# Cross-attention row maxima in key pieces of 512, 512, 512 and 65; outputs copied by ScalarE and multiplied by GpSimd

## What was changed

The 1601 keys of the maxima are cut into three pieces of 512 and a tail of 65. The tails of a head's four query tiles go into one bank and are reduced by one instruction, so that a round has 52 units and every step four. ACT copies the transposed output from PSUM to a new tile, `out_sb`; DVE takes the reciprocal from there, one step later than before, and POOL does the multiplication ahead of its addition. The moments of the first twelve tiles are taken together in step 2 of the last round, and ACT's square root for them comes one step later.

```diff
 QT = BANK // P
 ROUNDS = QB * GROUPS
 STEPS = KT
-CHUNKS = 4
-NMAX = QT * HG * CHUNKS
+WIDE = S2 // BANK
+CHUNKS = WIDE + 1
+TAIL = S2 - WIDE * BANK
+NMAX = HG * (QT * WIDE + 1)
 OUT_STEP = 2
 FEATS_STEP = STEPS - 7
 FINISH_STEP = STEPS - 5
...
 MB = 4
 
 
-def chunk(c):
-
-    edges = [0] + [S2 - (S2 // CHUNKS) * (CHUNKS - 1 - i) for i in range(CHUNKS)]
-    return slice(edges[c], edges[c + 1])
-
-
 def max_units():
 
-    lower = [(2 * pair, t, c) for pair in range(HG // 2) for t in range(QT) for c in range(CHUNKS)]
-    upper = [(2 * pair + 1, t, c) for pair in range(HG // 2) for t in range(QT) for c in range(CHUNKS)]
-    light = (OUT_STEP + STEPS - 1 - FINISH_STEP) % STEPS
-    slots, odd = [], False
-    for k in range(STEPS):
-        halves = [upper, lower, upper, lower]
-        if k != light:
-            halves.append(lower if odd else upper)
-            odd = not odd
-        slots.append([half.pop(0) for half in halves])
+    lower, upper = ([(2 * pair + half, t, c) for pair in range(HG // 2) for t, c in [(t, c) for t in range(QT) for c in range(WIDE)] + [(None, WIDE)]]
+                    for half in range(2))
+    slots = [[half.pop(0) for half in (upper, lower, upper, lower)] for k in range(STEPS)]
     assert not lower and not upper
     return slots
 
...
         for r in range(ROUNDS):
             for k in range(STEPS):
                 target, js = units_of(r, k)
-                for j in js[:HG]:
+                for j in js:
                     use("max", target, j)
                 event = event_of(r, k)
                 if event:
                     use(*event)
-                for j in js[HG:]:
-                    use("max", target, j)
         self.place["out", ROUNDS - 1, 0] = self.place["out", ROUNDS - 2, 0] + MB
 
     def bank(self, kind, r, j=0):
...
     with ExitStack() as st:
         q_feats = [sb(st, f"q_feats{g}", [P, HG // 2, BANK], FP16) for g in range(GROUPS)]
         probs = [sb(st, f"xprobs{i}", [P, HG, BANK]) for i in range(2)]
-        part_max = [sb(st, f"part_max{i}", [P, QT * HG, CHUNKS]) for i in range(2)]
+        part_max = [sb(st, f"part_max{i}", [P, QT, HG, CHUNKS]) for i in range(2)]
         neg_max = sb(st, "xneg_max", [P, QT * HG])
         shift = sb(st, "shift", [P, QT * HG])
         max_tok = sb(st, "max_tok", [P, QT, 2, 2, HG // 2], FP16)
         max_rows = sb(st, "max_rows", [2 * HG, BANK], FP16)
         outT = sb(st, "outT", [P, BANK])
+        out_sb = sb(st, "out_sb", [P, BANK])
         total_inv = sb(st, "xtotal_inv", [P, QT, HG])
         normal = sb(st, "normal", [P, QT, HG, W])
         s_ps = [ps(st, f"xs_ps{i}", [P, BANK]) for i in range(SB)]
...
         out_full = sem("out_full")
         out_read = sem("out_read")
         total_ready = sem("total_ready")
+        normal_ready = sem("normal_ready")
         x2_ready = sem("x2_ready")
         freed = {"max": max_read, "feats": feats_read, "rows": rows_read, "out": out_read}
         block = st.enter_context(nc.Block())
...
             def residual(r):
 
                 qb, g = divmod(r, GROUPS)
+                view = out_sb[:].rearrange("p (t h w) -> p t h w", t=QT, h=HG)
+                pool.wait_ge(total_ready, r + 1)
                 pool.wait_ge(out_read, r + 1)
+                nc.gpsimd.tensor_tensor(normal[:], view[:, :, :, 0:W], total_inv[:].rearrange("p t (h a) -> p t h a", a=1).to_broadcast([P, QT, HG, W]),
+                                        ALU.mult).then_inc(normal_ready, 1)
+                pool.wait_ge(normal_ready, r + 1)
                 heads = x_sb[:, qb * QT:(qb + 1) * QT, g * HG * W:(g + 1) * HG * W]
                 nc.gpsimd.tensor_tensor(heads, heads, normal[:].rearrange("p t h w -> p t (h w)"), ALU.add).then_inc(x2_ready, 1)
 
...
                 if r:
                     act.wait_ge(out_full, r)
                 nc.scalar.activation(outT[:], o_ps[:], ACT.Copy).then_inc(out_copied, 1)
+
+            def out_rows(r):
+
+                act.wait_ge(out_full, r + 1)
+                if r:
+                    act.wait_ge(x2_ready, r)
+                nc.scalar.activation(out_sb[:], m_ps[ring.bank("out", r)][:], ACT.Copy).then_inc(out_read, 1)
 
             feats(0)
             feats(1)
...
                                              scale=1.0 / GAIN).then_inc(exps_done, 1)
                     if k == 0 and r:
                         copy_out(r - 1)
+                    if k == OUT_STEP and r:
+                        out_rows(r - 1)
                     if k == FEATS_STEP and r + 2 < ROUNDS:
                         feats(r + 2)
                     if k == MAX_STEP and r + 1 < ROUNDS:
                         rows(r + 1)
-                    if r == ROUNDS - 1 and k == EARLY_STEP + 1:
+                    if r == ROUNDS - 1 and k == EARLY_STEP + 2:
                         quantiser.roots(act, range(EARLY * QT), 1)
             copy_out(ROUNDS - 1)
+            out_rows(ROUNDS - 1)
             preload(ACT.Sqrt)
 
         @block.vector
...
             def maxes(js, r):
                 for j in js:
                     h, t, c = FLAT[j]
-                    cols = chunk(c)
+                    bank, parts = m_ps[ring.bank("max", r, j)], part_max[r % 2]
                     dve.wait_ge(max_mm, r * NMAX + j + 1)
                     if j == 0 and r >= 2:
                         dve.wait_ge(neg_ready, r - 1)
-                    nc.vector.tensor_reduce(part_max[r % 2][:, t * HG + h, c:c + 1], m_ps[ring.bank("max", r, j)][:, 0:cols.stop - cols.start], AX.X,
-                                            ALU.max).then_inc(max_read, 1)
+                    if c < WIDE:
+                        nc.vector.tensor_reduce(parts[:, t, h, c:c + 1], bank[:], AX.X, ALU.max).then_inc(max_read, 1)
+                    else:
+                        nc.vector.tensor_reduce(parts[:, :, h, c], bank[:, 0:QT * TAIL].rearrange("p (t n) -> p t n", t=QT), AX.X, ALU.max).then_inc(max_read, 1)
 
             def finish_max(r):
 
                 dve.wait_ge(max_read, (r + 1) * NMAX)
                 if r:
                     dve.wait_ge(shift_ready, r)
-                nc.vector.tensor_reduce(neg_max[:], part_max[r % 2][:], AX.X, ALU.max, negate=True).then_inc(neg_ready, 1)
-
-            def residual(r):
-
-                view = m_ps[ring.bank("out", r)][:].rearrange("p (t h w) -> p t h w", t=QT, h=HG)
-                dve.wait_ge(out_full, r + 1)
+                nc.vector.tensor_reduce(neg_max[:], part_max[r % 2][:].rearrange("p t h c -> p (t h) c"), AX.X, ALU.max, negate=True).then_inc(neg_ready, 1)
+
+            def inverse(r):
+
+                view = out_sb[:].rearrange("p (t h w) -> p t h w", t=QT, h=HG)
+                dve.wait_ge(out_read, r + 1)
+                if r:
+                    dve.wait_ge(normal_ready, r)
                 nc.vector.reciprocal(total_inv[:], view[:, :, :, W]).then_inc(total_ready, 1)
-                dve.wait_ge(total_ready, r + 1)
-                if r:
-                    dve.wait_ge(x2_ready, r)
-                nc.vector.tensor_tensor(normal[:], view[:, :, :, 0:W], total_inv[:].rearrange("p t (h a) -> p t h a", a=1).to_broadcast([P, QT, HG, W]),
-                                        ALU.mult).then_inc(out_read, 1)
 
             def moments(tile, r):
 
...
                 for k in range(STEPS):
                     target, js = units_of(r, k)
                     maxes(js, target)
-                    if k == OUT_STEP and r:
-                        residual(r - 1)
-                    t = k - OUT_STEP - 2
-                    if r and r % GROUPS == 0 and 0 <= t < QT:
-                        moments((r // GROUPS - 1) * QT + t, r)
+                    if k == OUT_STEP + 1 and r:
+                        inverse(r - 1)
+                    if r == ROUNDS - 1 and k == EARLY_STEP - 1:
+                        for tile in range(EARLY * QT):
+                            moments(tile, EARLY * GROUPS)
                     if k == FINISH_STEP and r + 1 < ROUNDS:
                         finish_max(r + 1)
                     if r == ROUNDS - 1 and k == EARLY_STEP:
...
                         dve.wait_ge(quantiser.std_ready, 1)
                         for b in range(EARLY):
                             quantiser.normalise(dve, b, splits.q_all[:, b * QT:(b + 1) * QT, :])
-            residual(ROUNDS - 1)
+            inverse(ROUNDS - 1)
             for t in range(QT):
                 moments((QB - 1) * QT + t, ROUNDS)
 
...
 
                 for j in js:
                     h, t, c = FLAT[j]
-                    cols = chunk(c)
                     half = slice(h % 2 * HALF_ROWS, h % 2 * HALF_ROWS + C_ROW)
-                    nc.tensor.matmul(slot("max", r, j)[:, 0:cols.stop - cols.start], q_feats[r % GROUPS][half, h // 2, t * P:(t + 1) * P],
-                                     key_feats[half, (r % GROUPS * HG + h) // 2, cols], start=True, stop=True).then_inc(max_mm, 1)
```

(10 more changed lines are left out.)

## What the kernel has to compute

```python
def _L0_xattn_ref(x_q, x_k, x_v, mask, Wq, bq, Wk, bk, Wv, bv):
    ...
    scores = jnp.einsum('bhqw,bhkw->bhqk', q, k) / np.sqrt(W).astype(np.float32)
    m = mask[:, None, None, :].astype(scores.dtype)
    scores = scores - 10000.0 * (1.0 - m)
    p = jax.nn.softmax(scores, axis=-1)
    h = jnp.einsum('bhqk,bhkw->bhqw', p, v)
    return h.transpose(0, 2, 1, 3).reshape(x_q.shape[0], x_q.shape[1], D)
...
x = x + _L0_attn_ref(_layernorm(x, axis=-1), ...)
x = x + _L0_xattn_ref(_layernorm(x, axis=-1), ctx_1024, ctx_1024, ...)
x = x + _L0_ffn_ref(_layernorm(x, axis=-1), ...)
```

## The kernel as it stood

| | |
|---|---|
| time, median of 3 runs | 1021.76 us (1017.94 to 1022.14) |
| the profiled execution's own time | 1016.82 us |
| its span in the profile | 1015.0 us |
| PE busy | 858.7 us (85%) |
| DVE busy | 792.7 us (78%) |
| ACT busy | 626.5 us (62%) |
| POOL busy | 206.4 us (20%) |
| mean granted clock of PE | 0.909 |

### Its profile

How to read it: one execution, slowest core, us unless ns; L and a number is a source line. 1 busy time by engine, 2 the same in 40 slices (tenths; PEclk the granted TensorE clock), 3 DMA queues, 4 the chain that set the end, 5 groups by cost and what they waited for, 6 DMA issues and landing times. The chain is left out here.

```text
span 1015.0 us, 17351 instructions
## 1 busy us (share of the span) xinstructions
PE 858.7 (85%) x6800; PEld 377.0 (37%) x6802; DVE 792.7 (78%) x1564; ACT 626.5 (62%) x1100; POOL 206.4 (20%) x243
## 2 busy tenths in 40 slices
PE   5989999978779999999999999999999997631027
PEld 3656666754542233333333333333333322310025
DVE  6643232355569999999999999999999945499987
ACT  1123122220130599989889898999989898565545
POOL 1489100030030001101010101001010002157725
PEclk9999999999775699999999999999999999765558
DMA  9100000000000000000000000000000000000002
GB/s 328 64 1 0 1 1 1 1 1 0 1 1 0 1 2 2 1 2 2 2 2 2 2 2 2 2 2 2 2 2 2 2 2 1 0 0 0 0 1 83
DMA packets 8511, 13.26 MB, mean 13 GB/s; under 512 B 941, under 2 KB 6766, under 8 KB 8174
## 3 DMA queue, kind: packets, MB, share of 16 engines
q1 hardware_dynamic: 8286, 11.36, 3.3%
q10 hardware_dynamic: 144, 0.79, 0.2%
HBM read 9.92 MB, written 2.10 MB: 12 GB/s over the span
## 5 line engine op out<-in xcount | busy, mean ns | idle before, releaser
L1165 DVE TENSOR_REDUCE part_max<-m_ps 128x1 f32<-128x400 f32 (+1 forms) x1024 | 500.6, 566 | 10.3 <-PE m_ps L1250 10.2
L1143 ACT ACTIVATE xprobs<-xs_ps 128x512 f32<-128x512 f32 x805 | 429.7, 596 | 55.3 <-PE xs_ps L1269 44.6
L1280 PE MATMUL xo_ps<-xprobs,values_sb 128*32 128x256 f32 (+1 forms) x3328 | 268.7, 394 | 14.4 <-ACT xprobs L1143 6.3
L1250 PE MATMUL m_ps<-key_feats,q_feats 50*128 50x400 f16 (+1 forms) x1024 | 274.3, 352 | 2.3 <-ACT q_feats L1115 1.1
L1269 PE MATMUL xs_ps<-q_feats,key_feats 52*128 52x512 f16 x805 | 229.8, 386 | 0.3 <-ACT xprobs L1143 0.3
L1280 PEld LDWEIGHTS xo_ps<-xprobs,values_sb 128*32 128x32 f32 (+1 forms) x3328 | 67.5, 108 | 142.7 <-ACT xprobs L1143 97.2
L1250 PEld LDWEIGHTS m_ps<-key_feats,q_feats 50*128 50x128 f16 x1024 | 73.0, 94 | 127.9 <-DVE part_max L1165 119.7
L1269 PEld LDWEIGHTS xs_ps<-q_feats,key_feats 52*128 52x128 f16 x805 | 58.8, 95 | 96.8 <-ACT xprobs L1143 55.3
L454 ACT ACTIVATE probsT<-tp 128x512 f32<-128x512 f32 (+3 forms) x34 | 18.7, 550 | 110.7 <-PE tp L402 110.7
L461 DVE TENSOR_REDUCE neg_max<-s_ps 128x1 f32<-128x129 f32 (+15 forms) x16 | 20.7, 1292 | 82.4 <-PE s_ps L394 82.4
L413 PE MATMUL o_ps<-v_sb,probsT 128*128 128x256 f32 x302 | 74.6, 384 | 0.0
(11 more groups left out here) (192 smaller groups left out, 945.6 us busy)
## 6 DMA issues: line engine op xcount, KB each, us to landing
x_sb<-x_dram SPq DMA_DIRECT2D x4, 512.0 KB, 9.1
ctx_sb<-ctx_in_dram SPq DMA_DIRECT2D x1, 1536.0 KB
out_dram<-x_sb SPq DMA_DIRECT2D x3, 512.0 KB, 3.0
cos_sb<-cos_dram SPq DMA_DIRECT2D x4, 256.0 KB, 8.7
sin_sb<-sin_dram SPq DMA_DIRECT2D x4, 256.0 KB, 8.8
w1f<-w_dram SPq DMA_DIRECT2D x1, 1024.0 KB, 10.5
w2f<-w_dram SPq DMA_DIRECT2D x1, 1024.0 KB, 11.5
q_feats<-max_rows SPq DMA_DIRECT2D x64, 2.0 KB
```

The lines of the kernel that those rows point to most:

```text
L1143: nc.scalar.activation(probs[n % 2][0:keys, h, :], score_bank(r, k, h)[0:keys, :], ACT.Exp, scale=1.0 / GAIN).then_inc(exps_done, 1)
L1165: nc.vector.tensor_reduce(part_max[r % 2][:, t * HG + h, c:c + 1], m_ps[ring.bank("max", r, j)][:, 0:cols.stop - cols.start], AX.X, ALU.ma ...
L1250: nc.tensor.matmul(slot("max", r, j)[:, 0:cols.stop - cols.start], q_feats[r % GROUPS][half, h // 2, t * P:(t + 1) * P], key_feats[half, ( ...
L1280: last = nc.tensor.matmul(o_ps[h * 32:(h + 1) * 32, cols], values_sb[0:keys, k, g * HG + h, :], probs[n % 2][0:keys, h, cols], start=k == ...
```

## Forecast, written ahead of the run

VectorE was taken to set the pace in the cross-attention: 1.5 us saved in each of 15 rounds and nearly 1 us ahead, 23 us, less 3 us for waits and the end, gave 20 us less, 1002 us, between 994 and 1011.

## Timing with the edit

New time over old: 0.974, so faster.

The changed kernel took 994.39 us (median of 4 runs, 992.75 to 996.38) against 1021.95 us before (4 runs, 1017.94 to 1022.40): a ratio of 0.974, 95% interval 0.9709 to 0.977. The kernel before ran on two levels, near 1017 and near 1022 us, in all its runs of this study, and the profiled execution of before (1016.82 us) is on the lower one; between the two profiled executions, 1016.82 and 994.37 us, the gain is 22.5 us.

The account below looks back on a forecast made before the run.

Parts of the forecast that it names:

- VectorE sets the pace before the change: Cross-attention: VectorE reduces almost without a gap through a round of 32.36 us, 34 pieces of 400 keys in 16.57 us.
- A reduction of 512 columns at 0.60 us and one of four tails at 0.345 us: Maxima: estimated times per reduction, against a pitch of about 0.485 us for 400 keys; each further column costs about 1 ns.
- The round by the pieces: Cross-attention round: reductions take 30.2 us (48 x 0.60 + 4 x 0.345) instead of 31.0 us (64 x 0.485).
- The multiplication taken off VectorE: Cross-attention outputs: moving the multiplication off VectorE saves another 0.34 us in each of 15 rounds.
- 0.1 us a round for waits: Cross-attention rounds: allowance for waits with VectorE and ScalarE both nearly full, 1.5 us in all.
- The moments: Cross-attention rounds: taking the moments off VectorE saves about as much as the multiplication's 0.34 us per round on average.
- The pass ahead of the first round: Maximum pass before the first cross-attention round: nearly 1 us less.
- The end: Last round, without maxima: unhidden copy, then reciprocal, POOL's multiplication and its addition of 0.73 us in sequence, about 1.5 us together.
- The strongest way to the other side: Cross-attention: ScalarE's idle time is lag, its round becomes 32.36 + 0.60 us, kernel 1032 us; slower by over 0.5%: chance 0.03.

## Review

### Why the prediction was right, and where it was not

The direction was right, and the 994.39 us measured lie just inside the range, at its lower end. The main cause of the gain is the coarser cutting of the maxima, which gives VectorE, the engine that sets the pace, less to do: with the pieces alone the kernel took 998.29 us, a ratio of 0.9781 out of the whole change's 0.974, and a plain round of the cross-attention (one without moments) fell from 32.36 to 31.19 us; the whole change has 31.17 us.

- **VectorE sets the pace before the change.** Right. Taking four moments of 0.34 us each out of a round of the kernel before, and nothing else, shortened that round by 1.30 us. In the kernel with the pieces alone, second reductions worth 0.8 us a round were put back on VectorE, and nothing else was altered; a plain round grew by 0.76 us and the kernel by 12.2 us, on another chip.
- **A reduction of 512 columns at 0.60 us and one of four tails at 0.345 us, 0.8 us a round less.** Right but for rounding, 1.0 us by the measured pitches: the pitch was 0.598 us for 512 columns, and two tails lasted 0.76 us together. The columns to be read are the same as before, so what is saved is the fixed part of 12 instructions a round. From 0.485 us for 400 columns and 0.598 us for 512 that part is about 0.08 us; from 0.335 us for the 260 columns of four tails and 0.598 us it is 0.06 us. The Trainium skill ("VectorE: DVE Perf Modes", the section on the TRN2 errata) gives a read of PSUM 120 cycles plus one a column at 0.96 GHz, a fixed cost of 0.125 us; by an estimate from that figure 12 instructions would be worth 1.5 us. One instruction's duration in the trace, 681 ns for 512 columns, is near that rule's 658 ns; from start to start in a row the fixed part is smaller, and that decides.
- **The round by the pieces.** Mis-sized: 0.8 us was forecast and 1.17 us came. A wait of 0.41 us a round for TensorE, behind the transposes of the query features, went as well. In the trace of the kernel before, TensorE sends no matmul for the maxima for 1.67 us there, while three banks of 400 columns hold 1.46 us of work for VectorE; three of 512 hold 1.79 us and could bridge it. This was not isolated: the order of TensorE's matmuls around that place changed with the pieces too.
- **The multiplication taken off VectorE, 0.34 us a round.** This step failed. The instruction left, and the round did not shorten. With the output move alone the kernel had a ratio of 1.0019, and a wait of 0.46 us stood ahead of the reciprocal. With everything but the output move the 15 rounds took 467.8 us, as long as with it. In the kernel before, TensorE sends no matmul for the maxima for 1.43 us while it transposes the output, and VectorE's reciprocal and multiplication stand at the end of that time; by the rows, the multiplication filled a wait. In the changed kernel ScalarE's new copy fits into idle time that ScalarE had behind the output's transposes, 0.65 and 0.36 us with everything but the output move, and VectorE gets the freed time back as a wait of 0.41 us for TensorE. The forecast saw that both engines would be nearly full, but allowed only 0.1 us a round for waits between them. In the changed kernel with 5.4 us a round of VectorE's reductions left out, the round shortened by only 0.26 us, to 30.91 us.
- **The moments, about 0.34 us a round.** Right, a little high: moved alone they took 1.30 us from each of the three rounds that had held them, 3.9 us or 0.26 us a round on average, and gave a ratio of 0.9952.
- **The pass ahead of the first round, nearly 1 us.** From its first reduction to its end it took 31.4 us before and 30.9 us after, 0.5 us less, and it started as much later.
- **The end, 1.5 us more.** Half right. The output move lengthens the stretch from the last maximum pass to the end, to 194.1 us from the 193.1 us that it takes with everything but that move. But the moments, moved there alone, shorten it by 1.6 us, which the sum left out; from the kernel before to the changed one it went from 194.3 to 194.1 us. ScalarE's and GpSimd's timelines of the changed kernel at the end:

```profile
840.46 0.60 ACT L1125 ACTIVATE outT<-xo_ps 128x512 f32<-128x512 f32 x1 [1.19 <-PE xo_ps L1289]
841.80 0.60 ACT L1132 ACTIVATE out_sb<-m_ps 128x512 f32<-128x512 f32 x1 [0.75 <-PE m_ps L1266]
```

```profile
842.77 0.62 POOL L1075 TENSOR_TENSOR normal<-out_sb,xtotal_inv 128x256 f32<-128x256 f32 x1 [4.86 <-DVE xtotal_inv L1187]
843.47 0.72 POOL L1079 TENSOR_TENSOR x_sb<-x_sb,normal 128x256 f32<-128x256 f32 x1
```

  Copy, reciprocal, multiplication and addition follow each other here, as the forecast had it.
- **The strongest way to the other side, ScalarE's copy lengthening every round by 0.60 us.** It did not happen, for the idle time at the output took the copy. In eight rounds ScalarE's exponentials had 25.6 us of idle time before, 14.0 us with everything but the output move, since the rounds are shorter, and 10.2 us in the changed kernel. With 5.4 us a round taken off VectorE they still had 9.0 us, so there was little left to give.

The sum over the rounds, 22 us less 1.5 us for waits, came near the 22.4 us traced because errors offset each other: 0.37 us a round too little for the pieces (1.17 us measured), 0.34 us too much for the outputs (nothing measured). That is luck in the sum, not in the direction. The first round's 1.1 us of extra gain, in which TensorE left its half clock earlier (345.1 instead of 347.7 us), was not in the forecast either. The profiled executions differ by 22.5 us, near the 20 us that were forecast. The rest of the 7.6 us between forecast and measurement is mostly the starting point: the median of 1021.76 us from which 20 us were taken lies 5 us over the profiled execution, 1016.82 us, from which the rows came.

### What to carry to other kernels

A row of short reductions back to back is paid by the instruction as well as by the column, so fewer and wider pieces are a gain that can be worked out from two pitches in the trace. Taking an instruction off the engine that sets the pace pays only as far as the next engine lets it: look at the idle time of the others in the same stage first, see whether the engine would have had anything to do where the instruction stands, and see what wait appears there. When several edits are made at once, a sum that comes out right does not show that its terms were; here one part of three gave nothing, and only running the parts alone told so.

### What was not expected of the hardware

The kernel before ran on two levels with nothing between them: in 23 runs on one chip either 1016.4 to 1018.1 us, with a mean granted clock of 0.906 to 0.911, or 1021.9 to 1023.1 us, at 0.903 to 0.905. No trace shows the upper level. The kernel with the new pieces and moments, outputs as before, took 992.33 and 993.56 us in two executions and 997.38 to 998.70 us in four. Its trace is of one of the four, 998.30 us, and shows an offset of the same size ahead of the first round (335.6 instead of 330.5 us): from 63.3 to 76.9 us TensorE's granted clock was 0.5, that is 1.2 GHz, where the other seven traces of this study have 1.0 until 221 us. In the 3.3 us ahead of the fall TensorE was busy for 1.3 us; in the same 3.3 us of the changed kernel's trace, where the clock did not fall, for 0.8 us. By an estimate from these rows, 13.6 us at half take 0.007 off the mean granted clock of 1015 us, about what parts the two levels of the kernel before; whether it is the same thing stays open.
